# Attention with a mixture of experts on one core: the expert products start fourteen cycles later in the schedule

## What was changed

`FIRST_UP`, the cycle of the first expert step, goes from 47 to 61. All that is placed relative to it moves along: the loads of expert weights and routes, the final products, the additions, the point at which the split passes from GpSimd to VectorE, and `LAST`. The number of steps before cycle 256 goes from 209 to 195, and the number behind it from 47 to 61.

```diff
@@ -37,7 +37,7 @@
 CYCLES = UNITS * PER
 LEAD = 12
 HALVES = B * 2
-FIRST_UP = 2 * PER * 2 + 15
+FIRST_UP = 2 * PER * 2 + 29
 BLOCKS = HALVES * E
 UPS = BLOCKS * CH
 DOWN_AFTER = 3
```

## The computation

```python
def reference(x, ...):
    h = _layernorm(x, axis=-1) * (1 + ca) + sa
    x = x + ga * attn(h)      # q, k, v = h @ Wqkv; softmax(q k^T * scale * alpha + beta) * gamma
...                           # out = attn @ (v * (1 + ka)); out @ Wproj + bproj
    h = _layernorm(x, axis=-1) * (1 + cb) + sb
    return x + gb * ffn(h)

def ffn(x):
    t = x @ W_in + b_in
    probs = softmax(t @ W_gate + b_gate)
...                           # route: the two largest of probs, normalised, zero elsewhere
    mid = relu(einsum('nd,edh->neh', t, W1) + b1)
    eout = einsum('neh,ehd->ned', mid, W2) + b2
    return einsum('ne,ned->nd', route, eout) @ W_out + b_out
```

## The kernel as it stood

| | |
|---|---|
| time, median of 3 runs | 1163.07 us (1162.29 to 1164.03) |
| profiled execution | 1153.03 us, its span 1151.1 us |
| busy: PE, DVE, ACT, POOL | 1046.4, 864.2, 778.9, 647.0 us |
| chain that ended last, by engine | PE 75%, DVE 14%, ACT 5% |
| granted clock, 160 to 200 / 200 to 240 / 240 to 280 us | 1.00 / 0.78 / 0.88 |
| granted clock, 215 to 235 / 235 to 248 us | 0.66 / 0.55 |
| PE busy, 303 to 362 us | 58.67 of 59.00 us, granted clock 1.00 |
| PE, DVE busy, 1090 to 1140 us | 45.75, 44.65 of 50.00 us |

### Profiler output for the unedited kernel

The page is one execution under the profiler, slowest core; times in us unless marked ns, Lnnn a source line. Parts: engine busy times, 40 slices in busy tenths (PEclk is TensorE's granted clock), DMA queues, the critical chain, the costliest instruction groups (busy, mean ns, idle before and its releaser), DMA issues.

```text
span 1151.1 us, 19207 instructions
## 1 busy us (share of the span) xinstructions
PE 1046.4 (91%) x6248; PEld 500.5 (43%) x6248; DVE 864.2 (75%) x1611; ACT 778.9 (68%) x1438; POOL 647.0 (56%) x817
## 2 busy tenths in 40 slices
PE   4567788889999999999999999999999999999797
PEld 3222222324454444444444445444544454445565
DVE  6866778777787777877778778877887778704797
ACT  2057768667876777778777787778777877785342
POOL 3814376235766566656656666667665666663221
PEclk9568879779999999999999999999999999999899
DMA  4515656505444444344442434243444442334363
GB/s 121 157 42 181 206 167 216 189 33 137 116 132 113 141 122 131 106 119 127 130 125 88 142 107 133 88 141 123 132 122 125 129 124 83 106 116 133 116 209 112
DMA packets 91257, 147.91 MB, mean 129 GB/s; under 512 B 14372, under 2 KB 32600, under 8 KB 91160
## 3 DMA queue, kind: packets, MB, share of 16 engines
q1 hardware_dynamic: 91160, 146.70, 42.1%
HBM read 114.54 MB, written 31.59 MB: 127 GB/s over the span
## 4 chain that ended last, share of the span: by engine, by line
PE 75%; DVE 14%; ACT 5%; issue 4%; DMA 1%; POOL 1%; SPq 0%; DVEq 0%; POOLq 0%; ACTq 0%
PE ps L504 19%; PE ps L489 18%; PE ps L468 12%; PE ps L470 9%; PE ps L469 9%; DVE mxp L814 6%; ACT probs L697 4%; DVE mid_lo L975 3%; DVE weighted L966 1%; PE ps L494 1%; PE ps L592 1%; DVE mid_hi L974 1%; PE ps L632 1%; PE ps L611 1%; PE ps L627 1%
## 5 line engine op out<-in xcount | busy, mean ns | idle before, releaser
L814 DVE TENSOR_REDUCE mxp<-ps 128x1 f32<-128x512 f32 x1024 | 655.8, 684 | 184.5 <-PE ps L489 173.8
L697 ACT ACTIVATE probs<-ps 128x512 f32<-128x512 f32 x1024 | 556.1, 595 | 243.7 <-PE ps L494 242.1
L489 PE MATMUL ps<-K,Q 24*128 24x512 f32 x1024 | 270.7, 523 | 75.2 <-DVE mxp L814 36.8
L504 PE MATMUL ps<-probs,V 128*32 128x512 f32 x2048 | 283.3, 626 | 0.2 <-ACT probs L697 0.2
L1100 POOL TENSOR_TENSOR mid_lo<-mid,mid_hi 128x512 fp32r<-128x512 f32 x209 | 267.6, 1280 | 16.7
L489 PEld LDWEIGHTS ps<-K,Q 24*128 24x128 f32 x1024 | 102.6, 191 | 393.6 <-DVE mxp L814 332.1
L494 PE MATMUL ps<-Q,K 32*128 32x512 f32 x1024 | 264.6, 510 | 0.0
L1099 POOL CAST mid_hi<-mid 128x512 fp32r<-128x512 f32 x209 | 128.1, 613 | 213.9 <-ACT mid L697 213.8
L697 ACT ACTIVATE mid<-ps,b1T 128x512 f32<-128x512 f32 x256 | 177.1, 692 | 48.7 <-PE ps L470 25.7
L468 PE MATMUL ps<-t_hi,w_hi 128*128 128x512 f32 x256 | 125.2, 489 | 0.0
L1108 POOL TENSOR_TENSOR accT<-accT,weighted 128x512 f32<-128x512 f32 x64 | 83.7, 1308 | 71.7 <-DVE weighted L966 71.7
(11 more groups left out here) (183 smaller groups left out, 803.2 us busy)
## 6 DMA issues: line engine op xcount, KB each, us to landing
w_hi<-w_dram SPq DMA_DIRECT2D x128, 256.0 KB, 3.0
w_lo<-w_dram SPq DMA_DIRECT2D x128, 256.0 KB, 4.1
route_bc<-route_dram SPq DMA_DIRECT2D x64, 256.0 KB, 4.1
K<-k_dram SPq DMA_DIRECT2D x128, 96.0 KB
o_dram<-oT SPq DMA_DIRECT2D x32, 256.0 KB, 2.0
Q<-q_dram SPq DMA_DIRECT2D x128, 48.0 KB
w_raw<-in_L_ffn_W SPq DMA_DIRECT2D x16, 256.0 KB, 4.4
w_dram<-w_hi SPq DMA_DIRECT2D x8, 512.0 KB, 2.7
```

Source lines behind the costliest of these rows:

```text
L489: mm(a_bank(("max", c, k, i)), Q[wm % BUFS][s, P * nt:P * (nt + 1)], K[wm % BUFS][s, HALF * mh:HALF * (mh + 1)], start=True, stop=True).th ...
L504: m = mm(ps[STRIP * j:STRIP * (j + 1), O_BANK, :], V[:, w // (2 * NG), at:at + STRIP], probs[:, c % 2, j, :], start=(mt == 0), stop=(mt == ...
L697: return act_fn(dst, b_bank(key)[part, cols] if src is None else src(b_bank(key)), func, **kw).then_inc(sig("b_drained"), 1)
L814: red(mxp[:, wm % 2, i // 2, i % 2, 2 * k + j:2 * k + j + 1], a_bank(("max", c, k, j)), X, ALU.max).then_inc(sig("a_drained"), 1)
```

## Forecast, written ahead of the run

TensorE was taken to bound steady overlap, the score-bank ring the stretch before the first expert product, and a ScalarE, VectorE, TensorE loop the tail. -50.9 + 43 + 22.3 = +14.4 us gave 1177.5 us, between 1170 and 1188.

## On the chip

Run time went up by 3.4%.

The changed kernel took 1210.2 us (1192.17 to 1219.59, 4 runs) beside 1162.68 us for the kernel before (1155.95 to 1164.03): a ratio of 1.034, 95% interval 1.020 to 1.048. The ratios here leave out runs more than 1.5% above the fastest of their kernel, two of these four among them, while the medians have them in. It is slower, as forecast, by three times what was forecast (47.5 us between the medians, 40 by the ratio), and it scatters more. The profiled execution took 1209.49 us, its span 1207.3 us.

A forecast was written before the change was run, and what follows sets the result against it.

The forecast's parts named there:

- Added behind the last exponential: After the last exponential: fourteen cycles of experts alone, with nothing to hide them, 1.60 us each, add 22.3 us.
- Removed ahead: Cycles 47 to 61: fourteen cycles in which scores and experts ran together go away, 3.6 us each, 50.9 us.
- Put in their place: Cycles 47 to 61: fourteen cycles of scores alone replace the overlapped ones, at 3.1 us each, 43 us in all.
- the slow pace: Case for the fourteen scores-alone cycles: 4.26 us each throughout, making the whole change +31 us.
- The offset against the second stage: Over seven halves: the later start moves each weighting and final product against the second stage, a few us either way.
- The rival on the fast side: In the 183 remaining overlapped cycles: the new offset takes 0.1 us from each, 18 us, giving 1159 us; chance of faster 0.04.

## Afterwards

### Why the prediction had the direction right and the size wrong

It forecast slower with 0.91, at 1177.5 us between 1170 and 1188. The kernel took 1210.2 us. Its sum had three terms and a guess that the rest would be a few us either way. Two of the terms held; the third and the guess failed. In what follows a cycle is one entry of the kernel's list of work, 255 is the last one with exponentials, and an expert step is the up product, relu, split and down product of one cycle.

**Added behind the last exponential: right.** Fourteen expert steps with nothing to hide them were put at 22.3 us, from eight steps that took 12.77 us. Between the relu of cycle 274 and the last one the trace has 45.6 us for 28 steps before and 68.2 us for 42 steps after: 22.6 us. This is the largest single cost of the change.

**Removed ahead: right.** The fourteen overlapped cycles were put at 50.9 us; they had taken 51.0.

**Put in their place: mis-sized, 43 us forecast, 60.3 measured.** This step failed. The prediction had two paces of such cycles, 2.90 us each at full clock and 4.26 us near half clock (0.61 over those seven cycles, not the 0.55 to 0.78 that it gives), and chose 3.1 because the new cycles carry little of the second stage. At the slow pace its own sum gives 1194 us, above the 1188 at which its range ended. What decided here is the granted clock. It had fallen before these cycles began, in both kernels. In the kernel before the first expert products began within cycle 47, and the clock stood at 1.00 again 3 us later; in the changed one nothing took their place, TensorE waited about 0.8 us in each cycle for VectorE to empty a score bank (a buffer that TensorE writes scores into), and the clock stayed at 0.50 (1.2 GHz) for 75 us, until 3.7 us behind the first expert product. So taking the three to six matmuls of the experts out of each of the fourteen cycles saved nothing: they took 9.3 us more than with the experts in them, instead of the 8 us less of the forecast. With three matmuls of which no result is used put into each of those cycles, where TensorE waits anyway, they took 42.6 us, close to the forecast's 43, and the whole kernel 1183.2 us instead of 1210.2 (ratio 1.019 instead of 1.034). So the half clock was worth 17.7 us of the 60.3. The Trainium skill says on its page "TensorE: Matmul & The Clock Gate", in "What's actually happening", that "the default state is throttled, and activity releases the throttle"; the trace agrees, with 0.50 for 60.3 us without the extra work and 1.00 from 4 us on with it.

Where the extra work is put matters as much as that it is there. Three matmuls between scores and values brought the clock back too, and the cycles took 3.64 us each at 1.00, since most of their 0.97 us was added; six of them held 1.00 and saved nothing (64.0 us for the fourteen).

**The offset against the second stage: named, and far under-sized.** This step failed too: for moving the experts' weighting and final products against the second stage it put "a few us either way", with no row behind it. Measured were 12.5 us in the overlapped part and 6.6 us in the nineteen cycles behind the last exponential, all to the slow side, though not all of it is the offset (below). A block of experts has four steps, and the start moved by 14, which is not a multiple of four. So in each half two of the eight additions on GpSimd (1.3 us each) came to lie beside a VectorE instruction of the second stage, which waited it out: the longest `xn` (the norm's result) took 1.32 us instead of 0.69, `route` (the experts' weights per token) 1.31 instead of 0.39, once each in a half, and cycles 8 and 16 behind each half's end took 0.59 us more each. Starting the experts two cycles later than before, with the same remainder modulo four and hardly any delay, made the kernel 20 us slower (1182.4 us), of which its trace has 9.1 us in cycles 61 to 255. Starting them sixteen cycles later, with the remainder of before, brought cycles 8 and 16 back (3.47 and 4.01 us). Moving only the additions, with the final products and their stores, two cycles on in the changed kernel brought 32 overlapped cycles from 125.0 to 123.1 us (123.0 before), and VectorE's busy time in four halves from 397.1 to 388.6 us with the same 697 instructions. The Trainium skill has the rule on its page "SBUF — State Buffer", in "Who interferes with whom": VectorE and GpSimd share a pair of ports, and an instruction that needs the pair while the other engine holds it waits until that one's instruction has ended, rather than running slower. The trace agrees: the pair of `xn` that met an addition ended within 0.1 us of it.

**The rival on the fast side: the place was right, the sign wrong.** It said that the new offset might take 0.1 us from every overlapped cycle. It added 0.065 us to each (12.5 us over 194 cycles).

So the main causes of the 51 us that the two traces differ by from cycle 47 on are: 22.6 us for fourteen exposed steps; 19.1 us for the offset with what the clock did in those stretches; and 9.3 us because the fourteen cycles without expert work ran at half clock, where at full clock they would have given some 8 us back. Two things are not parted. Of the 6.6 us behind the last exponential, some are the clock. From the relu of cycle 256 to that of 274 it took 45.1 us before with the clock low for 7 us, 51.7 us after with 19 us, 48.9 and 49.2 us with 14 us in two kernels of the same offset, and 46.0 us with 7 us in the kernel that started sixteen cycles later. And the run-to-run scatter of the changed kernel, 27 us over four runs (for the kernel before 8 us over four, 21 and 13 over seven), goes with its mean granted clock (0.903 for 1219.6 us, 0.935 for 1192.2); why the clock falls in one run and not in the next was not tried. Nor did a run join the two remedies, the extra matmuls and an offset by a multiple of four.

### What to carry to other kernels

Where a stretch loses TensorE work, price it at the pace that the trace shows at the low clock as well as at the full one (60.3 and 42.6 us here). Extra work that is to hold the clock belongs at the place where the engine waits, not beside it (42.6 us against 54.3). When a periodic chain is shifted, take the shift modulo its period and look which instructions of VectorE and GpSimd come to stand side by side; a shift by a multiple of the period moves the work and keeps the meeting points, as the shift by sixteen did here. Overlap is paid back at the unhidden price of the steps that are left over, which can be read from the tail that is there already (1.60 us a step read there, 1.62 measured).

### What was not expected of the hardware

TensorE was busy for 50.1 of 60.3 us at the granted clock of 0.50, so a high busy share does not say that the clock is up: the slow matmuls themselves fill the time (1.94 us for the values of a cycle instead of 1.07). With the same scores and maxima the stretch was done in 60.3 us at 0.50 in two kernels, and in a third in 57.3 us at 0.56, as the clock came up there for 7 us by itself; what let it up was not found. And time that an instruction of VectorE spends waiting for the port counts as busy: 8.5 us more of it with the same instructions was the plainest sign of the collision, next to a growth of the stretch by 8.0 us.
